# Causal mask by GpSimd after the exponential, router logits from extra matmul columns, second norm's scale by VectorE, and orders from searched ranks

## What was changed

Four edits. The mask of `cross` is no longer written by matmuls: a new GpSimd step `later` sets the masked entries of `pts` to zero after the exponential, and `mix` waits for it. The router's logits come from 8 more columns each in the `b_v` and `c_out` projections, put together from the row's mean and inverse deviation; the transposes `c_x1T` and the projection `c_logits` are gone, and two small one-time folds (`l_turn`, `l_fold`) make the columns. The second norm of a tile is centred and scaled by VectorE (`t_center`), GpSimd only takes the root, and `d_scale` on the gathered rows is gone. The order's ranks have one age factor for each stage and a table of 130-odd offsets by kind of step.

```diff
-        self.add(k("pe", "cross"), 1.6 + s, k("act", "turn"), reader=k("act", "cross"))
+        self.add(k("pe", "cross"), 1.45, k("act", "turn"), reader=k("act", "cross"))
         self.add(k("act", "cross"), 2.1, k("pe", "cross"))
+        if a != 1:
+            self.add(k("pool", "later"), 2.05, k("act", "cross"))
...
-def plan(s, soon, age, banks=4):
+AGE = {"a": 4.25, "t": 3.5, "g": 5.25, "e": 4.5}
+BIAS = {
+    ("act", "a_T", None): 20.0, ("act", "a_cT", None): -25.0, ("act", "a_kv", None): 36.0, ("act", "b_T", None): -22.0, ("act", "b_k", None): 28.0,
...
-    rest = {k: v - age * k[2] for k, v in rest.items()}
+    rest = {k: v - AGE[part_of(k)] * k[2] + BIAS.get((k[0], k[1], k[3]), 0.0) for k, v in rest.items()}
...
+                elif name == "later":
+
+                    n = NUMBER[b, a]
+                    s.after("act", "cross", b, a)
+                    w = pts[n % 2].rearrange("p (h q) -> p h q", h=H)
+                    s.end(pool.affine_select(out=w, in_=w, compare_op=ALU.is_ge, fill=0.0, base=0, pattern=[[0, H], [1, P]], channel_multiplier=-1))
...
                     s.after("dve", "c_place", b)
+                    s.after("dve", "c_norm", b)
...
-                    s.end(root_and_shift(tile_rstd2[v], tile_nmr2[v], tile_mv2[v]))
+                    s.end(inverse_root(tile_rstd2[v], tile_mv2[v]))
...
-                elif name == "d_scale":
-                    pool.wait_ge(gathered[u], 16 * (i + 1))
-                    s.end(pool.tensor_tensor(q_tok[SLOTS + u], q_tok[SLOTS + u], r_n2[:, 0, :], ALU.mult))
...
                 s.after("act", "turn", b, a)
                 empty("cross", b, a)
-                if a != 1:
-                    causal(maskT_bf)
...
-                                  start=(a == 1), stop=True, skip_group_check=True)
+                                  start=True, stop=True, skip_group_check=True)
...
-                s.after("act", "cross", b, a)
+                if a == 1:
+                    s.after("act", "cross", b, a)
+                else:
+                    s.after("pool", "later", b, a)
...
-                    s.end(project(m[:, 0:D + H], xT[u], w_vz))
+                    s.after("dve", "l_gain", 0)
+                    s.end(project(m[:, 0:D + H + E], xT[u], w_vz))
...
-                    s.end(project(m[:, 0:D], qT[u], w_out))
-                elif name == "c_x1T":
-                    s.after("dve", "c_norm", b)
-                    s.end(transposes(m, halves(x1[u][:, 0:D])))
-                elif name == "c_logits":
-                    s.after("act", "c_x1T", b)
-                    s.end(project(m[:, 0:E], oT[u], w_route))
+                    s.after("dve", "l_fold", 0)
+                    s.end(project(m[:, 0:D + E], qT[u], w_out))
...
                     act.activation(zt[u][:, :], m[:, D:D + H], ACT.Tanh, scale=0.5)
+                    act.copy(raw[u], m[:, D + H:D + H + E])
...
                     m = filled("c_out", b)
+                    s.after("act", "b_v", b)
+                    own.mark(dve.tensor_tensor(raw[u], m[:, D:D + E], raw[u], ALU.add))
+                    own.join()
...
-                    m = filled("c_logits", b)
-                    own.mark(dve.tensor_tensor(logits[k][:, :], m[:, 0:E], r_route[:, :], ALU.add))
+                    s.after("pool", "c_rstd", b)
+                    s.after("dve", "c_out", b)
+                    own.mark(dve.scalar_tensor_tensor(out=raw[u], in0=minus_csum[:, :], scalar=mv[u][:, 0:1], in1=raw[u], op0=ALU.mult, op1=ALU.add))
+                    own.join()
+                    own.mark(dve.scalar_tensor_tensor(out=logits[k][:, :], in0=raw[u], scalar=rstd[u][:, 0:1], in1=r_route[:, :], op0=ALU.mult, op1=ALU.add))
...
+                elif name == "t_center":
+
+                    v = b % XSLOTS
+                    s.after("dve", "t_stat2", b)
+                    s.end(dve.scalar_tensor_tensor(out=ye[v], in0=ye[v], scalar=tile_mv2[v][:, 0:1], in1=r_n2[:, 0, :], op0=ALU.subtract, op1=ALU.mult))
...
-                    s.after("pool", "d_scale", b)
+                    dve.wait_ge(gathered[u], 16 * (i + 1))
```

More of the change, by code:

```diff
@@ L114, in core @@
         self.add(k("act", "turn"), 0.28, k("pe", "turn"))
-        self.add(k("pe", "cross"), 1.6 + s, k("act", "turn"), reader=k("act", "cross"))
+        self.add(k("pe", "cross"), 1.45, k("act", "turn"), reader=k("act", "cross"))
         self.add(k("act", "cross"), 2.1, k("pe", "cross"))
-        self.add(k("pe", "mix"), 1.1, k("act", "cross"), values, reader=k("act", "mix"))
+        if a != 1:
+            self.add(k("pool", "later"), 2.05, k("act", "cross"))
+        self.add(k("pe", "mix"), 1.1, k("act", "cross") if a == 1 else k("pool", "later"), values, reader=k("act", "mix"))
         self.add(k("act", "mix"), 0.6, k("pe", "mix"))
@@ L145, in all_steps @@
     for k in range(E):
-        s.add(sp("w_down", k), 0.33, sp("zero", ZEROS - 1), begin=120.0 + 4 * k)
+        s.add(sp("w_down", k), 0.33, sp("zero", ZEROS - 1), dve("l_fold", 0), begin=120.0 + 4 * k)
     s.add(sp("rows", 0), 2.2, begin=24.0)
@@ L152, in all_steps @@
     s.add(dve("z_fold", 0), 1.8, begin=18.0)
+    s.add(dve("l_gain", 0), 0.4, dve("z_fold", 0))
+    s.line(0, [("pe", "l_turn", 0.45), ("act", "l_turn", 0.6), ("pe", "l_fold", 0.8), ("dve", "l_fold", 0.7)], dve("l_gain", 0))
     for b in range(B):
@@ L163, in all_steps @@
                    ("dve", "b_res", 0.45), ("dve", "b_stat", 0.95), ("pool", "b_rstd", 0.62), ("dve", "b_norm", 0.47),
-                   ("pe", "b_T", 0.23), ("act", "b_T", 0.39), ("pe", "b_v", 0.92), ("act", "b_v", 0.65)], act("mix", b, 0))
+                   ("pe", "b_T", 0.23), ("act", "b_T", 0.39), ("pe", "b_v", 0.97), ("act", "b_v", 0.85)], act("mix", b, 0))
         s.wait(dve("b_res", b), pool("a_bias", b))
-        s.wait(pe("b_v", b), dve("z_fold", 0))
+        s.wait(pe("b_v", b), dve("z_fold", 0), dve("l_gain", 0))
         s.add(pool("b_bias", b), 0.8, dve("b_norm", b), sp("rows", 0))
@@ L173, in all_steps @@
         s.line(b, [("pe", "c_o", 0.45), ("dve", "c_o", 0.65), ("pe", "c_oT", 0.23), ("act", "c_oT", 0.39), ("pe", "c_gate", 0.87),
[L174 to L177, removed]
+                   ("act", "c_gate", 0.6), ("dve", "c_gate", 0.5), ("pe", "c_out", 0.87), ("dve", "c_out", 0.7), ("dve", "c_stat", 0.95),
+                   ("pool", "c_rstd", 0.62), ("dve", "c_norm", 1.1)], act("mix", b, 1))
+        s.line(b, [("dve", "c_route", 1.5), ("pe", "c_place", 0.4), ("dve", "c_place", 0.55), ("pool", "c_scatter", 1.05)], pool("c_rstd", b))
+        s.wait(pool("c_scatter", b), dve("c_norm", b))
+        s.wait(pe("c_out", b), dve("l_fold", 0))
         s.line(b, [("act", "c_sum", 0.22), ("dve", "c_sum", 0.85)], dve("c_route", b))
@@ L186, in all_steps @@
             s.wait(act("a_cT", b), pe("a_kv", u), sp("keep_c", u))
-            s.wait(act("a_T", b), pe("c_logits", u))
+            s.wait(act("a_T", b), dve("c_gate", u))
             s.wait(act("a_kv", b), pe("c_o", u))
@@ L207, in all_steps @@
         s.wait(dve("t_out", t), pool("t_bias", t))
+        s.add(dve("t_center", t), 0.52, dve("t_stat2", t), sp("rows", 0))
+        s.wait(act("t_norm2", t), dve("t_center", t))
         s.wait(pe("t_hid", t), *[sp("w_up", k) for k in range(E)])
@@ L265 @@
          (("act", "cross"), ("pe", "mix")))
-def plan(s, soon, age, banks=4):
+AGE = {"a": 4.25, "t": 3.5, "g": 5.25, "e": 4.5}
+BIAS = {
+    ("act", "a_T", None): 20.0, ("act", "a_cT", None): -25.0, ("act", "a_kv", None): 36.0, ("act", "b_T", None): -22.0, ("act", "b_k", None): 28.0,
+    ("act", "b_oT", None): 30.0, ("act", "b_qT", None): -8.0, ("act", "b_v", None): -12.0, ("act", "c_gate", None): 41.0, ("act", "c_oT", None): 31.0,
+    ("act", "c_sum", None): 11.0, ("act", "cross", 0): -21.0, ("act", "cross", 1): -11.0, ("act", "cross", 2): 17.0, ("act", "d_T", None): 9.0,
+    ("act", "d_norm", None): -13.0, ("act", "d_qT", None): 22.0, ("act", "e_T", None): -36.0, ("act", "e_norm", None): 25.0,
+    ("act", "e_oT", None): -5.0, ("act", "g_kT", None): 28.0, ("act", "g_v", None): 27.0, ("act", "l_turn", None): -96.0, ("act", "mix", 0): -2.0,
+    ("act", "mix", 1): -28.0, ("act", "mix", 2): 48.0, ("act", "t_gelu", None): 3.0, ("act", "t_norm", None): -4.0, ("act", "t_norm2", None): -15.0,
+    ("act", "t_rows", None): 26.0, ("act", "t_weigh", None): -32.0, ("act", "turn", 0): -26.0, ("act", "turn", 1): 70.0, ("act", "turn", 2): 25.0,
+    ("dve", "a_norm", None): -1.0, ("dve", "a_q", None): 5.0, ("dve", "a_stat", None): -11.0, ("dve", "b_norm", None): -2.0,
+    ("dve", "b_o", None): 53.0, ("dve", "b_q", None): -2.0, ("dve", "b_res", None): 71.0, ("dve", "b_stat", None): 11.0,
+    ("dve", "c_gate", None): 10.0, ("dve", "c_norm", None): -1.0, ("dve", "c_o", None): 13.0, ("dve", "c_out", None): 9.0,
+    ("dve", "c_place", None): -1.0, ("dve", "c_route", None): -1.0, ("dve", "c_stat", None): -1.0, ("dve", "d_q", None): 1.0,
```

(90 more changed lines are left out.)

16 lines of the change are left out of this document (7 added, 9 removed), and 10 rows, old and new, of the table BIAS.

## The program it belongs to

```python
x = x + xattn0(ctx, ln(x))                     # attention a = 0, causal within 128 rows
# the second part, with src = ln(x); attention a = 1, no mask
x1 = _ln(src + attn, n1_g, n1_b)
logits = x1 @ moe_gate_w + moe_gate_b
top_v, top_i = jax.lax.top_k(logits, 2)
wts = jax.nn.softmax(top_v, axis=-1)
chosen = jnp.max(top_i, axis=-1)
sel = expert(chosen)(x1)                       # 256 -> 512, layer norm, gelu, 512 -> 256, + x1
x = x + _ln(x1 + sel * jnp.sum(wts), n2_g, n2_b)
x = x + xattn1(ln(x), ctx)                     # attention a = 2, causal, rotary
x = x + adapters(x)                            # weighted sum of 8 of 32 matrices
```

## Where the time went without the edit

| | |
|---|---|
| time, median of 3 runs | 683.42 us (682.62 to 684.45) |
| the profiled execution's own time | 685.89 us |
| its span | 684.2 us |
| mean granted TensorE clock | 0.968 of full |
| TensorE busy | 618.1 us (90%) |
| VectorE, ScalarE, GpSimd busy | 444.7, 370.3, 267.7 us (65, 54, 39%) |
| chain that ended last, TensorE's share | 72% |
| exponential (L1157), 96 of them, two to a step | 1022 ns each |
| row maximum (L1304), one to a step | 2290 ns each |

### Profiler output for the unedited kernel

How to read it: one execution, slowest core, us unless ns; L and a number is a source line. 1 busy time by engine, 2 the same in 40 slices (tenths; PEclk the granted TensorE clock), 3 DMA queues, 4 the chain that set the end, 5 groups by cost and what they waited for, 6 DMA issues and landing times.

```text
span 684.2 us, 20065 instructions
## 1 busy us (share of the span) xinstructions
PE 618.1 (90%) x7944; PEld 471.3 (69%) x7944; DVE 444.7 (65%) x1309; ACT 370.3 (54%) x835; POOL 267.7 (39%) x646
## 2 busy tenths in 40 slices
PE   3999999999899999999978899999937899989996
PEld 3877777888778777788856566665824566766664
DVE  2636665578873555556888588666758766888543
ACT  1655545655446555565521667677762556665443
POOL 5243232222240222211231475666458855443322
PEclk9999999999999999999988999999977799999998
DMA  7998954651210200000115747454031111010000
GB/s 195 316 298 289 305 184 155 199 159 20 70 57 17 73 17 10 17 25 2 43 47 159 231 138 199 132 155 120 29 109 33 34 32 50 27 55 3 17 18 31
DMA packets 63316, 69.60 MB, mean 102 GB/s; under 512 B 10480, under 2 KB 55160, under 8 KB 63224
## 3 DMA queue, kind: packets, MB, share of 16 engines
q1 hardware_dynamic: 60728, 63.81, 30.3%
q0 software_dynamic: 1536, 4.33, 2.0%
q10 hardware_dynamic: 960, 0.20, 0.1%
HBM read 40.83 MB, written 30.47 MB: 104 GB/s over the span
## 4 chain that ended last, share of the span: by engine, by line
PE 72%; ACT 10%; DVE 5%; POOL 4%; issue 4%; DMA 4%; ACTq 1%; POOLq 0%; SPq 0%; DVEq 0%
PE ps L889 18%; PE ps L881 9%; PE ps L896 9%; PE ps L958 8%; PE ps L939 7%; PE ps L971 7%; PE ps L1093 5%; ACT pts L1157 5%; PE ps L1083 4%; PE ps L917 3%; PE ps L954 2%; ACT arenas L1226 2%; DMA x_keep<-arenas 1%; DMA arenas<-in_x 1%; DVE negmax L1304 1%
## 5 line engine op out<-in xcount | busy, mean ns | idle before, releaser
L1304 DVE TENSOR_REDUCE negmax<-ps 128x16 f32<-128x2048 f32 x48 | 109.9, 2290 | 63.9 <-PE ps L939 63.9
L1157 ACT ACTIVATE pts<-ps 128x1024 f32<-128x1024 f32 x96 | 93.1, 1022 | 69.5 <-PE ps L958 69.2
L881 PE MATMUL ps<-ident,arenas 128*128 128x128 f32 x452 | 74.7, 280 | 17.4 <-ACT arenas L1246 11.8
L881 PEld LDWEIGHTS ps<-ident,arenas 128*128 128x128 f32 x452 | 53.7, 143 | 35.6 <-ACT arenas L1246 12.2
L784 POOL TENSOR_TENSOR rstd<-mv,minus_half 128x1 f32<-128x1 f32 x64 | 37.0, 578 | 84.9 <-DVE mv L1270 84.5
L800 POOL CAST parts<-negmax 128x16 bf16<-128x16 f32 x48 | 10.2, 212 | 140.2 <-DVE negmax L1304 140.2
L1093 PE MATMUL ps<-w,arenas 128*128 x176 | 42.8, 387 | 4.0 <-ACT arenas L1226 3.5
L958 PE MATMUL ps<-arenas 32*128 32x128 f32 x960 | 44.4, 302 | 0.0
L954 PE MATMUL ps<-maxT,sel 32*128 32x128 bf16 x768 | 44.3, 218 | 0.0
L1093 PEld LDWEIGHTS ps<-w,arenas 128*128 128x128 f32 x176 | 32.0, 190 | 15.5 <-issue 11.9
L1083 PE MATMUL ps<-w,arenas 128*128 x88 | 41.3, 596 | 0.4 <-DVE arenas L1453 0.2
(11 more groups left out here) (330 smaller groups left out, 1518.6 us busy)
## 6 DMA issues: line engine op xcount, KB each, us to landing
sorted_x<-zeros SPq DMA_DIRECT2D x29, 528.0 KB, 5.9
arenas<-table SPq DMA_DIRECT2D x22, 388.5 KB, 3.3
w<-in_w SPq DMA_DIRECT2D x16, 512.0 KB, 4.9
arenas<-sorted_x SPq DMA_DIRECT2D x22, 132.0 KB, 2.5
sorted_x<-arenas SPq DMA_DIRECT2D x22, 128.0 KB, 2.4
c_in<-in_ctx SPq DMA_DIRECT2D x16, 128.0 KB, 2.9
table<-in_b SPq DMA_DIRECT2D x1, 2048.0 KB
pts<-cT_keep SPq DMA_DIRECT2D x16, 128.0 KB, 2.7
```

The source lines that it names most:

```text
L881: last = pe.transpose(dst[:, n * P:(n + 1) * P], x, ident[:, :])
L1157: ins = act.activation(pts[n % 2][:, k * 8 * P:(k + 1) * 8 * P].rearrange("p (a k) -> p a k", a=2), x_all4[:, 2 * k:2 * k + 2, :], ACT.Exp ...
L1304: s.end(dve.tensor_reduce(negmax[n % 2][:, :, :], x_all4.rearrange("p r (g k) -> p r g k", g=4), AX.X, ALU.max, negate=True))
```

## Timing with the edit

Run time went down by 4.2%.

The changed kernel takes 654.95 us (median; 652.55 to 656.99) beside 683.64 us of the kernel before: a ratio of 0.958, 95% interval 0.9535 to 0.9624. Run again on another chip, beside the kernel before there, it took 657.32 us, ratio 0.9596 (0.9563 to 0.963).

What follows compares the result with a forecast made beforehand. TensorE was taken to bound the kernel where most of the change acts; 683.4 - 30 (removed work) - 1 (dropped scale) + 2 (VectorE) + 5 (queueing, imperfect orders) gave about 659 us, range 646 to 672.

Steps and rivals of the forecast that it cites:

- could add or take some us: The reordering of the whole kernel's instructions: might add or take some us, with no term in the sum.
- nearly one for one: Routed attention stages and third attention: TensorE work removed shortens the span almost equally, if its order finds something to run.
- 23 earlier: Before the tiles: 23 us of the about 30 us gain from removed TensorE work.
- about 30 us: Whole kernel: TensorE work removed, less about 3 us given back; 23 before the tiles, 7 in the last stage.
- The mask's term: Both masked attentions: dropping the transposed mask removes 14.1 us of TensorE over 32 steps, half in each.
- The logits path's: Router: dropping the logits projection removes 8.5 us for 16 blocks, and the x1 transposes 10.6 us at most.
- the x1 transposes: Router's logits path: 4 instructions a block at 0.165 us removed from TensorE, 10.6 us at most.
- another 7 us: Last stage: 7 us of the about 30 us gain from removed TensorE work.
- the way to the other side: Masked steps: selections hold up GpSimd's splits, each of 32 loses 1.5 us, 48 in all, about 700 us; slower 0.04.
- The selection: GpSimd in masked attentions: 2.0 us each, 31 us per attention; fits but loads GpSimd, and `mix` comes 2 us later.
- the 2 us allowed for it: Tile stage: VectorE gets 22 more operations of about 0.45 us, 10 us; 2 us allowed in the sum.
- The 1 or 2 us for the dropped scale of the gathered rows: Start of the last stage: dropping the scale of gathered rows may save 1 or 2 us more.

## Afterwards

### Why the prediction's number held and its reason did not

The prediction said 659 us, range 646 to 672, and 654.95 was measured. The number is near by luck, for a wrong reason.

**The main cause.** The gain comes from the fitted order of instructions. Ranks are the numbers by which the build-time scheduler picks among ready steps. The kernel before with nothing but ranks fitted to it (an age factor for each stage, an offset for each kind of step) runs in 0.953 of its time (0.9456 to 0.9599); the change with the old ranks (one age factor, 3.0) runs in 1.018 (1.0116 to 1.0253). The change as a whole is at 0.958. The prediction had put the reordering down as something that "could add or take some us".

**"Work taken from it there should shorten the span nearly one for one."** This is the step that failed. I read it from windows in which TensorE was busy 66.87 of 68 us and 56.46 of 60 us, and took the condition written behind it, that the order must find something to run, as met. Under the old ranks the count, which ends the routed stages, came at 365.6 us with the work removed and at 364.5 us with it: 1 us later, not 23 earlier. Up to there TensorE was busy 14 us less and idle 15 us more. First the kernel before, then the change with the old ranks (start:end, length, busy us of TensorE's matmuls, its weight loads, VectorE, ScalarE, GpSimd; granted clock, DMA share, GB/s):

```profile
0.00:364.50 364.50, 341.48 (x4950) 274.36 (x4951) 224.39 (x686) 184.58 (x434) 103.38 (x290) 0.98 0.38 119
```

```profile
0.00:365.60 365.60, 327.41 (x4612) 261.41 (x4612) 228.19 (x712) 179.91 (x435) 135.33 (x303) 0.98 0.37 117
```

Every queue runs a fixed order, so with steps gone the order that the old rule made left gaps instead. From 15 to 345 us the longest waits of TensorE with the old ranks (who waited for whom: us in total, times, longest) are:

```profile
PE ps L937 <- DVE arenas L1357: 2.6, 4, 0.8
PE ps L945 <- ACT arenas L1257: 2.6, 2, 1.5
PE ps L945 <- ACT arenas L1199: 2.4, 2, 1.6
```

many short ones, where the kernel before had none above this:

```profile
PE ps L881 <- DVE kv L1280: 1.1, 2, 0.5
```

From 100 to 200 us, TensorE is busy 89.88 us with the removed work and the old ranks, 95.28 before, and 98.27 in the changed kernel. First with the old ranks, then the kernel before, then the changed kernel:

```profile
100.00:200.00 100.00, 89.88 (x1189) 74.13 (x1187) 70.44 (x271) 52.98 (x136) 28.12 (x56) 1.00 0.39 123
```

```profile
100.00:200.00 100.00, 95.28 (x1264) 79.23 (x1265) 71.61 (x258) 53.92 (x131) 27.75 (x58) 0.98 0.36 111
```

```profile
100.00:200.00 100.00, 98.27 (x1381) 82.19 (x1380) 79.81 (x279) 58.47 (x147) 35.21 (x65) 1.00 0.40 123
```

The Trainium skill says in "TensorE: Matmul & The Clock Gate", section "Architectural detail: the array is 16× 32×32, not 1× 128×128", that TensorE's queue may pull weight loads ahead of matmuls under way and that VectorE's and ScalarE's queues are strictly first in, first out. The runs agree as far as they go: an edit of ranks alone, which changes only the orders, moved the kernel before by 4.7%.

That the order alone makes these gaps is argued. The change also puts a selection of 2 us between the exponential and `mix` in each masked step, and no run has the old ranks with the selection left out.

**What the fitted orders fill.** Between the experts and the third attention TensorE has little that is ready. In the kernel before it stood 10.5 us at one place, waiting for ScalarE's normalized rows:

```profile
PE ps L881 <- ACT arenas L1246: 10.5, 1, 10.5
```

With the old ranks on the change it was 12.4 us at the same place, in the changed kernel 3.8:

```profile
PE ps L937 <- ACT arenas L1323: 3.8, 1, 3.8
```

The filler is the key and value projections of the third attention, ready early and needed late. From the first to the last expert matmul the kernel before runs 62 of their 128 matmuls, the changed kernel 46, and the kernel before with fitted ranks only 22. Behind the last expert matmul, where the long wait is, the change with the old ranks has 8 of them left, the kernel before 12, the changed kernel 32 and the kernel before with fitted ranks 44; TensorE's longest wait there is 12.4, 10.5, 3.8 and 2.4 us in the same order. Their groups between the expert matmuls (first the kernel before, then the changed kernel, then the kernel before with fitted ranks):

```profile
L889 PE MATMUL ps<-w_kv,pts 128*128 128x256 f32 x62 | 15.6, 381 | 0.0
```

```profile
L945 PE MATMUL ps<-w_kv,pts 128*128 128x256 f32 x46 | 11.4, 380 | 0.0
```

```profile
L934 PE MATMUL ps<-w_kv,pts 128*128 128x256 f32 x22 | 5.9, 380 | 0.0
```

This is also why the time from the first to the last expert matmul (116.5, 108.2 and 100.3 us) says little of the experts' own cost: of its two differences, 8.3 and 7.9 us, these projections are 4.2 and 5.5.

**The clock follows the gaps.** In the 60-odd us behind the last expert matmul the mean granted clock is 0.81 in the kernel before and 0.86 in the changed one, with TensorE 43.28 of 62.7 and 46.65 of 61.6 us busy (first the kernel before, then the changed one):

```profile
497.30:560.00 62.70, 43.28 (x573) 29.56 (x571) 44.77 (x107) 30.31 (x62) 44.94 (x75) 0.81 0.19 55
```

```profile
468.40:530.00 61.60, 46.65 (x536) 33.19 (x536) 51.04 (x121) 32.29 (x68) 40.51 (x63) 0.86 0.19 56
```

In the kernel before the fall lies at the long wait: TensorE was busy 3.52 of 8 us, then not at all, and the clock went to its half (columns: TensorE's busy us, granted clock, DMA share, GB/s):

```profile
497.00:505.00 8.00, 3.52 (x18) 0.96 0.46 134
505.00:510.00 5.00, 0.00 (x0) 0.50 0.49 158
510.00:515.00 5.00, 2.56 (x7) 0.50 0.00 0
```

Over the span the mean clock is 0.968 before and 0.976 after. As the lower level is half of full speed (1.2 and 2.4 GHz), that is 2 x 0.032 x 684.2 = 44 us and 2 x 0.024 x 651.3 = 31 us at the lower one, so about 6 of the 24.9 us of busy time that went are the clock's and not removed work. That is an estimate; the kernel before with fitted ranks has 6.6 us less busy time (611.5) with every matmul in place and a mean clock of 0.975.

**The sum of removed work, "about 30 us", was too large.** With fitted ranks and nearly equal clocks (0.975 and 0.976), TensorE is busy 611.5 us without the edits and 593.2 with them: 18.3 us. The mask's term was about right: 14.1 us were put down, and with its matmuls put back TensorE was busy 14.8 us more. The logits path's was not: 19.1 us were put down, and with its work put back TensorE was busy 12.8 us more. A part of that was miscounted: the x1 transposes are two instructions a block, not four (each such transpose is one record; 32 fewer in all, not 64), so at 0.165 us each 5.3 us and not 10.6.

How much of the work reached the time, under the fitted orders: with the mask's matmuls back TensorE had 6.6 us more to do before the count, and the count came 6.1 us later, against 7 predicted for that attention; with the logits path's work back it had 10.3 us more, and the count came 7.0 us later, against 19.1 predicted. So up to the count "nearly one for one" held in part once the orders were fitted. First the changed kernel, then the mask's matmuls back, then the logits path's work back:

```profile
0.00:342.10 342.10, 320.32 (x4625) 261.13 (x4625) 232.79 (x713) 181.61 (x437) 134.53 (x303) 1.00 0.40 126
```

```profile
0.00:348.20 348.20, 326.90 (x4881) 263.45 (x4881) 227.95 (x713) 181.87 (x437) 104.30 (x305) 1.00 0.39 124
```

```profile
0.00:349.10 349.10, 330.64 (x4715) 271.27 (x4715) 233.57 (x713) 181.68 (x437) 134.47 (x303) 0.99 0.39 123
```

In the last stage another 7 us were predicted and none came. Behind the last expert matmul, first the changed kernel, then the one with the mask's matmuls back and the selection taken away:

```profile
468.00:651.30 183.30, 155.05 (x2236) 113.26 (x2234) 139.59 (x330) 100.94 (x203) 113.78 (x193) 0.95 0.13 38
```

```profile
475.10:657.00 181.90, 161.75 (x2492) 116.23 (x2490) 130.99 (x330) 100.30 (x203) 83.31 (x193) 0.94 0.13 39
```

TensorE is idle 28 us there in the changed kernel and 20 with the matmuls back, and its wait for the row maximum is 6.5 us in all against 1.6. So in this stage the work that was taken off came back as idle time. Whether the missing matmuls make it or the added selection, these two runs do not tell apart.

**What came, and the way to the other side.** The selection was estimated at 2.0 us from two small ones and took 2013 ns. The centring took 486 ns, against 0.45 us predicted, and the 2 us allowed for it did not show: with the centring and the gain left out the kernel took 658.27 us beside 657.32. GpSimd did not become a bottleneck; the 700 us that I gave for splits held up behind selections came up with the old ranks (700.45 us), but there the routed stages end only 1 us late and TensorE waits for splits 3.6 us in all behind the experts, and no such 48 us shows. The 1 or 2 us for the dropped scale of the gathered rows were not tested alone.

**Whether the other edits help at all** depends on the orders: 12 us slower with the old ranks (700.45 beside 688.2), 6 us faster with ages alone (678.36 beside 684.67), level when each version has ranks fitted to it (0.958 and 0.953, intervals overlapping). They shorten the routed stages by 12.1 us under fitted ranks (count at 342.1 and 354.2 us) and by 10.3 under ages alone (352.9 and 363.2), and the part behind the count gives back 9.6 of it (309.2 and 299.6 us) and 4.8 (323.6 and 318.8); with the old ranks it is 11.3 us longer (331.0 and 319.7). Two profiles of the changed kernel differ by 5.1 us there (309.2 and 314.3), so it is the three pairs together that say it. A large part is work that was only moved: from the first to the last expert matmul the edits cost 7.9, 4.8 and 6.4 us (fitted, ages, old), and the third attention's projections run in that window are 5.5, 3.0 and 5.4 us more. The centring isn't the cause, and the mask's swap for the selection isn't either (308.8 us behind the count with the matmuls and no selection). The quality of two separate searches is mixed into the fitted pair, so why the last stage does not get shorter in return (183.3 and 180.5 us) stays open.

### What to carry to other kernels

Where every engine runs a fixed order made by a list scheduler, the order is a term of its own, and it can be larger than all the work that an edit removes: test the new order on the old kernel and the old order on the new kernel before crediting the edit. A window with TensorE 98% busy shows that work is binding under this order; after work is removed, the rule that made the order may turn all of it into idle time, as here (14 us less busy, 15 us more idle up to the count). Look for what is ready early and needed late (here the projections of the third attention) and see whether it is spent before the big gaps come.

The Trainium skill's "Perfetto Trace Analysis", section "Optimization Strategy", advises to interleave regimes with different limits and to look for what ends the gaps on the engine that should be busy. The runs agree: idle time from 66.1 to 42.3 us with all matmuls kept gave 0.953.

### What the runs showed of the hardware

The same kernel with the same orders differs between its two profiles in the last stage, and the clock there differs with it: the changed kernel had its count at 342.1 us in both, its last expert matmul began at 468.0 and 467.6 us, and then it took 183.3 us in one and 188.8 in the other, with clocks of 0.95 and 0.93 in that stretch and TensorE busy 155.1 and 160.3 us. A difference of 5 us in the last stage of one pair of profiles proves nothing here. At the count the scatter is smaller: with only the later centring step taken away it came at 343.5 us, 1.4 us off, so one of 6 us there stands out.

GpSimd's selection on 128x2048 f32 in place took 2013 ns, 0.98 ns an element, close to the 0.87 ns from its small ones; 32 of them beside a VectorE that was busy 73% did not lengthen the row maximum (2287 ns each, 2290 before).
